# Second norm of an AdaLN block: two fused VectorE instructions in place of three

**Profile.** How to read it: one execution, slowest core, us unless ns; L and a number is a source line. 1 busy time by engine, 2 the same in 40 slices (tenths; PEclk the granted TensorE clock), 3 DMA queues, 4 the chain that set the end, 5 groups by cost and what they waited for, 6 DMA issues and landing times. The chain is left out here.

```text
span 2054.9 us, 27260 instructions
## 1 busy us (share of the span) xinstructions
PE 1719.1 (84%) x9045; PEld 990.8 (48%) x9045; DVE 1221.5 (59%) x3302; ACT 667.7 (32%) x1376; POOL 414.5 (20%) x352
## 2 busy tenths in 40 slices
PE   4299999778999977899998878999881598889883
PEld 0276444657644455764445667444561243334431
DVE  2556887845678785576878656687878322222221
ACT  2313555122355521425452141455310122222221
POOL 2000111510011252000114300011332223333332
PEclk9699999899899998989999999999996799999997
DMA  8786212227731222663322167333214797789862
GB/s 350 270 205 174 64 73 75 103 90 216 192 75 73 69 98 80 209 183 74 111 69 79 55 201 202 84 96 99 76 46 139 205 284 241 214 236 269 251 165 39
DMA packets 105410, 299.60 MB, mean 146 GB/s; under 512 B 23590, under 2 KB 24242, under 8 KB 99222
## 3 DMA queue, kind: packets, MB, share of 16 engines
q1 hardware_dynamic: 94012, 271.17, 43.0%
q0 software_dynamic: 11264, 26.75, 6.3%
HBM read 221.85 MB, written 75.47 MB: 145 GB/s over the span
## 5 line engine op out<-in xcount | busy, mean ns | idle before, releaser
L1122 DVE CUSTOM_DVE_ANT_0 pD<-pD,mask 128x512 f32<-128x512 f32 (+3 forms) x512 | 284.3, 576 | 88.3 <-PE pD L1433 85.2
L845 ACT ACTIVATE p_buf<-pA 128x512 f32<-128x512 f32 (+3 forms) x512 | 242.4, 498 | 226.0 <-PE pA L1453 137.9
L728 POOL TENSOR_TENSOR od<-od,tmp 128x512 f32<-128x512 f32 x32 | 41.0, 1281 | 904.2 <-DVE tmp L1153 904.2
L1351 DVE SCALAR_TENSOR_TENSOR ye<-pC,gath,gbs 96x512 f32<-96x512 f32 x64 | 47.8, 747 | 284.5 <-DMA out<-ye,idu 239.1
L1449 PE MATMUL pA<-q_stk,k_stk 97*128 97x512 f32 (+3 forms) x512 | 198.9, 413 | 1.6 <-ACT p_buf L845 1.6
L1608 PE MATMUL pA<-weg,gt 128*96 128x384 f32 x512 | 193.7, 525 | 1.3 <-issue 0.7
L1433 PE MATMUL pD<-k_stk,q_stk 97*128 97x512 f32 (+3 forms) x512 | 190.2, 392 | 1.2 <-DVE mx L1122 0.8
L1122 DVE CUSTOM_DVE_ANT_0 pB<-pB,mask 128x512 f32<-128x512 f32 (+3 forms) x256 | 149.2, 583 | 50.6 <-PE pB L1433 49.0
L1467 PE MATMUL pC<-p_buf,v_rows 128*32 128x512 f32 (+3 forms) x1536 | 166.6, 506 | 2.0 <-ACT od L480 2.0
L1467 PE MATMUL pC<-p_buf,ones 128*32 128x512 f32 (+3 forms) x1536 | 164.1, 499 | 0.0
L845 ACT ACTIVATE p_buf<-pB 128x512 f32<-128x512 f32 (+3 forms) x256 | 124.3, 485 | 99.8 <-PE pB L1453 95.9
(11 more groups left out here) (224 smaller groups left out, 3020.6 us busy)
## 6 DMA issues: line engine op xcount, KB each, us to landing
weg<-in_w_gu SPq DMA_DIRECT2D x64, 768.0 KB, 7.4
q_stk<-scr_qk SPq DMA_DIRECT2D x48, 512.0 KB
k_stk<-scr_qk SPq DMA_DIRECT2D x48, 512.0 KB
wed<-in_w_dn SPq DMA_DIRECT2D x64, 384.0 KB, 5.6
scr_qk<-hi_s SPq DMA_DIRECT2D x64, 256.0 KB, 2.1
scr_qk<-lo_s SPq DMA_DIRECT2D x64, 256.0 KB, 2.3
x_rows<-in_x SPq DMA_DIRECT2D x10, 1024.0 KB, 7.8
wq<-scr_w SPq DMA_DIRECT2D x10, 1024.0 KB, 6.3
```

Of the source, the lines that this page charges most:

```text
L728: pool.tensor_tensor(od[:, 0, :], od[:, 0, :], tmp[:, 1, :], ALU.mult).then_inc(s["an"], 1)
L845: act.activation(p_buf[:, st % 2, j, q0:CH], score_bank[v % 3][:, q0:CH], ACT.Exp).then_inc(s["ex"], 1)
L1122: dve.tensor_tensor_reduce(unit_bank[n % 3][:, 0:w], unit_bank[n % 3][:, 0:w], mask[:, x0:x0 + w], 1.0, -3e38, ALU.add, ALU.max, mx[:, j, ...
L1351: dve.scalar_tensor_tensor(out=ye[r % NY][:, :], in0=pC[0:CAP, r % 2, :], scalar=gath[r % NW][:, bass.ds(e + D, 1)], in1=gbs[r % 2][:, :], ...
```

**Old kernel.**

- time, median of 3 (lowest to highest): 2055.16 us (2054.33 to 2059.71)
- profiled execution: time, span: 2056.61 us, 2054.9 us
- busy: PE, DVE, ACT, POOL: 1719.1, 1221.5, 667.7, 414.5 us
- the stage in batch 0, 362 to 418 us: PE, DVE, POOL busy: 43.92, 42.98, 30.04 us
- granted TensorE clock in it: 0.88 of full
- TensorE's matmuls idle in it, waiting for `h2b`: 11.4 us, 4 times
- VectorE L1239 (residual sum) in the whole program: x32, 0.691 to 1.697 us
- VectorE L1249, the first of the three instructions: x32, median 0.546 us
- VectorE L1251, the second: x32, median 0.693 us
- VectorE L1257, the third (into `h2b`): x32, 0.691 to 1.665 us, median 1.632 us
- GpSimd L740 (`rstd`): x32, median 0.802 us

**Reference program.**

```python
# x: (4, 1024, 512) f32, four batches
h = _layernorm(x) * (1 + ca) + sa
x = x + ga * attention(h)                  # 16 heads, causal
h = _layernorm(x) * (1 + cb) + sb          # the second norm: the change acts here
x = x + gb * (routed_moe(h) + shared_ffn(h))

def _layernorm(x, axis=-1, eps=1e-05):
    m = jnp.mean(x, axis=axis, keepdims=True)
    v = jnp.var(x, axis=axis, keepdims=True)
    return (x - m) / jnp.sqrt(v + eps)
```

**Change tried.** The row's mean is subtracted and the product with `cb1` taken in one `scalar_tensor_tensor`, which does not use 1/deviation; a second one multiplies by it and adds `sbm`. The wait for 1/deviation moves to the second, and a semaphore `cn` links the two.

```diff
                 def tile_norm(i):
-                    need(dve, "rs", i + 2)
                     if i:
                         need(dve, "h2", i)
-                    link(dve.tensor_scalar(tmp[:, 1, :], x2_rows[:, i, :], mv[:, i, 0:1], rstd[:, i:i + 1],
-                                           ALU.subtract, ALU.mult))
-                    link(dve.tensor_tensor(tmp[:, 1, :], tmp[:, 1, :], cb1[:, :], ALU.mult))
+                    dve.scalar_tensor_tensor(out=tmp[:, 1, :], in0=x2_rows[:, i, :], scalar=mv[:, i, 0:1], in1=cb1[:, :],
+                                             op0=ALU.subtract, op1=ALU.mult).then_inc(s["cn"], 1)
                     if i >= 2:
                         dve.wait_ge(s_hw[i % 2], 16 * (i // 2))
                         need(dve, "tr", i - 1)
                     else:
                         dve.wait_ge(s_qkw[i % 2], 256)
-                    dve.tensor_tensor(h2b[:, i % 2, :], tmp[:, 1, :], sbm[:, :], ALU.add).then_inc(s["h2"], 1)
+                    need(dve, "cn", i + 1)
+                    need(dve, "rs", i + 2)
+                    dve.scalar_tensor_tensor(out=h2b[:, i % 2, :], in0=tmp[:, 1, :], scalar=rstd[:, i:i + 1], in1=sbm[:, :],
+                                             op0=ALU.mult, op1=ALU.add).then_inc(s["h2"], 1)
```

More of the change, by code:

```diff
@@ L121 @@
     "rs": "1/deviation",
+    "cn": "centred rows times cb",
     "h2": "second normed, modulated rows",
```

**After the run.** Run time went down by 0.71%.

The changed kernel takes 2042.98 us (median of 6 runs, 2038.92 to 2049.66), the kernel before 2056.05 us (median of 6, 2054.33 to 2061.22): a ratio of 0.9929, 95% interval 0.9901 to 0.9956. That is 13 us less, where 18 us were forecast.

A forecast was written before the change was run, and what follows sets the result against it. VectorE and GpSimd were taken to pace each other, with TensorE following. Tile 5 coming 4.0 us earlier gave 16 us over four batches, up to 1 us each more from the clock made 18: 2037 us, range 2029 to 2047.

The forecast's parts named there:

- VectorE's additions and GpSimd's operations go one at a time: In the tile's norm stage, VectorE additions with both operands in SBUF and GpSimd operations alternate; `h_lo` takes 1.72, not 1.29 us.
- the period falls from 5.7 to about 5.4 us: Time per tile in the second norm; `od` held until 389.0, residual sum ending near 392.0 against 392.2.
- 0.69 us for each new instruction: Each new VectorE instruction takes 0.69 us like the nearest form; both run from 387.6 to 389.0, 1.4 us.
- tile 5 earlier by 4.0 us a batch: Tile 5's rows reach TensorE 4.0 us earlier: 1.5 us plus 5 to 6 periods at 0.3 to 0.4 us each.
- The tile's own rows: Normalisation, modulation and addition of one tile take 1.4 us, not 2.95, so its rows come 1.5 us earlier.
- The 0.3 to 0.4 us a period: Gain in each of 5 to 6 periods before tile 5, with a better start of tiles 0 and 1.
- up to 1 us a batch more from a kept clock: Shorter TensorE idle times than 3.23 us before tile 5 might keep its clock up, adding up to 1 us each batch.
- The fear that shorter, more frequent gaps would leave it at the low clock everywhere: TensorE at low clock in every tile: 0.6 us a tile, six tiles, four batches, 2070 us; slower by over 0.3%: 0.03.

**Why the prediction was right, and where it was not.**

**The main cause.** The kernel got 13 us faster because a tile's rows leave the second norm earlier, and because the first tiles of each batch follow each other faster, not because the tiles in the middle do. From the end of a tile's variance to the end of the `h2b` written behind it took 2.87 us before (399.03 to 401.90 us at tile 5 of batch 0) and 1.62 after (396.25 to 397.87): 1.25 us a batch. The step between the second and the third residual sum fell from 5.31 to 4.58 us, 0.73 us a batch. In three of four batches a wait of `od` for a late input load (0.3 to 0.75 us) went too, and about 0.2 us came from the later periods together. In sum tile 5, behind which TensorE is hardly stalled until the batch ends (its next wait in batch 0 is 0.7 us long), was turned 2.9, 2.2, 2.4 and 2.8 us earlier, 10.4 us in four batches. The routed experts began 11.7 us earlier; the medians differ by 13.1 us. Between that start and the end the profiled executions of nine kernels with the same code there took 444.8 to 455.9 us, so the last 1 or 2 us of the 13 have no cause shown. The forecast of the total, 18 us, came near although one of its main terms failed; the late loads, about 1.7 us in four batches, were in no term, and whether they went because of the change is not shown by one trace of each kernel.

**Right: VectorE's additions and GpSimd's operations go one at a time.** GpSimd's `od` (the next tile's input plus bias, which the next residual sum needs) takes 1.27 to 1.29 us when free. It took 1.72 us when the second fused instruction ran into it, ending 1.15 us after that instruction ended, and 1.27 us when a batch-norm statistics instruction of 0.69 us, with one tensor input, stood in its place; the period fell from 5.70 to 5.29 us with it. The Trainium skill, page "SBUF — State Buffer", section "SBUF: two separate sides", says that VectorE and GpSimd share one pair of ports, that a VectorE instruction with two SBUF inputs and a GpSimd operation that reads SBUF exclude each other on it, and that whichever starts first keeps it for its whole length while the other waits. The trace agrees: `od`, starting 0.18 us behind the fused instruction, took 0.43 us longer than when free.

**Wrong: the period falls from 5.7 to about 5.4 us.** It stayed: 5.68 before, 5.70 after. The chain of a period explains it. `h_lo` is GpSimd's low part of the turned rows. The last column is the kernel before with its first pass left out, so that two plain `tensor_tensor` instructions remain. From the start of `rstd`, the raising of the variance to -1/2:

| part of the period (us) | before | after | two plain instructions |
|---|---|---|---|
| until VectorE lets `od` go on | 1.12 | 1.53 | 1.26 |
| `od` from there | 1.13 | 1.15 | 1.14 |
| the last pass into `h2b`, between `od` and `h_lo` | 0.55 | - | - |
| `h_lo` | 1.13 | 1.25 | 1.24 |
| rest of the residual sum | 0.54 | 0.55 | 0.55 |
| statistics, variance, next `rstd` | 1.21 | 1.22 | 1.22 |
| sum | 5.68 | 5.70 | 5.41 |

The change takes the last pass out from between `od` and `h_lo`, as forecast, and pays by holding `od` longer at its start. The forecast took 0.69 us for each new instruction and next to nothing between them. The instructions took 0.74 and 0.75 us with 0.20 us in between. With two plain instructions of 0.69 us (the kernel before without its first pass, 2043.94 us in total) the period was 5.42 us, as forecast, and tile 5 came 1.4 us earlier still; so the step that failed is the price of the pair, 1.69 us in place of 1.41, and it used up what the period was to gain. Two causes were separated, with one run each: constants in place of the two pointer scalars (the [P, 1] operands with the mean and 1/deviation) brought the durations to 0.68 and 0.69 us and the period to 5.57 (2040.18 us in total); the waits put back where they stood before, and all work kept, brought the gap to 0.03 us and the period to 5.55 (2040.16 us). The price of 0.69 us was read from a fused instruction with a constant as its scalar. The page of the kernel before has one with a pointer scalar too, in the routed experts, and it takes 747 ns:

```profile
L1351 DVE SCALAR_TENSOR_TENSOR ye<-pC,gath,gbs 96x512 f32<-96x512 f32 x64 | 47.8, 747 | 284.5 <-DMA out<-ye,idu 239.1
```

The Trainium skill, page "VectorE: DVE Perf Modes", section "The TRN2 errata", gives (N+151)/0.96 ns for an fp32 `tensor_tensor`, 691 ns for 512 columns. The trace agrees for the plain instructions (median 693 ns before, 0.69 us where two of them remained); the fused ones with a pointer took 742 and 752 ns.

**Wrong in size: tile 5 earlier by 4.0 us a batch.** It was 2.6 us in the mean. The tile's own rows were put at 1.5 us and gave 1.25, and 2.5 us were put on the periods, which gave about 1.3. With the two plain instructions tile 5 did come 4.0 us earlier (34.79 us behind the last cast of attention, 38.80 before), so this miss is the price of the pair as well. The 0.3 to 0.4 us a period of the sum were also more than its own working gave: residual sums ending near 392.0 in place of 392.2 are 0.2 us, and the period of 5.42 was 0.26 us shorter.

**Wrong: up to 1 us a batch more from a kept clock.** TensorE still idled 3.20 us before tile 5 (3.23 before), and the same matmuls behind it still took 0.63 us. In batch 0 the clock did stay up in the middle tiles (granted 0.94 over the stage against 0.88), with idle times of 1.4 us in place of one of 3.15; in the other three batches the granted clock was 0.91, 0.88 and 0.88 before and 0.91 in each after. But TensorE only waited again sooner, since the rows came at the same pace. From tile 5's turn to tile 7's took 10.3 us in the mean before and 10.2 after, so a kept clock behind tile 5 can have given at most 0.2 us a batch. The fear that shorter, more frequent gaps would leave it at the low clock everywhere did not come true.

**Not a cause: the first instruction without 1/deviation.** With the wait put back ahead of the first instruction the kernel took 2044.48 us (9 runs, beside 2042.98), the period 5.63 us. That value is made a tile ahead of its use.

**What to carry to other kernels.**

When a pass is fused away on an engine that shares SBUF access with another, write the period as a chain through both engines and put each instruction at the duration of its exact form, pointer scalars included; an instruction that starts ahead of the other engine's operation delays it to its own end, so every 0.06 us there comes back in the period. A link between two dependent instructions is best waited for right behind the first: with two waits behind it, on the store and the turn, the gap was 0.03 us, and with the same two ahead of it 0.14 us. Where the total moves by several us for causes outside the stage, read a change of an early stage from the stage's own times in the trace.
